# Transposed copies of x and the edge attributes as inputs, and one PSUM eviction moved from VectorE to ScalarE, in a four-layer graph network

### What is the reference?

```python
def _gin_conv(x, src, dst, wa, ba, wb, bb):
    agg = jax.ops.segment_sum(x[src], dst, num_segments=N_NODES)
    h = x + agg
    h = jnp.maximum(h @ wa + ba, 0.0)
    return h @ wb + bb
...
# one of three attention layers
h = h_in @ Wl
a = (h @ asl)[src_f] + (h @ adl)[dst_f] + ea_f @ (Wel @ ael)
...
x = _layernorm(x + _L0_gnn_ref(x, edge_index, edge_weight, ...), axis=-1)
x = _layernorm(x + _L1_gnn_ref(x, edge_weight, ...), axis=-1)
x = _layernorm(x + _L2_gnn_ref(x, ...), axis=-1)
x = _layernorm(x + _L3_gnn_ref(x, edge_index, edge_attr_128, ...), axis=-1)
```

### Which lines change?

The launch lays out two more arrays, `x_t` and `attr_t`, padded and transposed by group. The dense stage loads a tile of `x_t` in addition to x and no longer transposes x on TensorE nor copies it out of PSUM on ScalarE. The edge stage loads `attr_t` in place of the attributes; its transposes and ScalarE's copy go. The first attention rows (`h0`) leave PSUM by two ScalarE activations at the place of the dropped copy, no longer by two VectorE copies.

```diff
@@ dense_part
-            xt = sb("xt", [D, GN]); ...
+            xt = sb("xt", [D, 2, GN]); ...
 @block.sync
                     if live(k, u, 0, DG):
+                        wait(sp, s["pe_a"], i - 1)
+                        sp.dma_start(xt[:, u % 2], a["x_t"][bass.ds(i, 1)].rearrange("g d n -> d (g n)")).then_inc(arrivedt[u % 2], 16)
                         wait(sp, s["dve_r"], i - UN + 1)
 @block.tensor
-                    if live(k, u, 0, DG):
-                        pe.wait_ge(arrived[u], 16 * (k + 1))
-                        wait(pe, s["act_x3t"], i - 7)
-                        for j in range(G4):
-                            m = nc.tensor.transpose(p_x[:, j * D:(j + 1) * D], x[:, u, j, :], self.ident[:])
-                        m.then_inc(s["pe_xt"], 1)
...
                     if live(k, u, 0, DG):
-                        pe.wait_ge(s["act_xt"], i + 1)
+                        pe.wait_ge(arrivedt[u % 2], 16 * (2 * k + u // 2 + 1))
                         wait(pe, s["act_a"], i)
                         for b in range(2):
-                            m = nc.tensor.matmul(p_a[...], self.w1a[:], xt[:, b * 256:(b + 1) * 256], start=True, stop=True)
+                            m = nc.tensor.matmul(p_a[...], self.w1a[:], xt[:, u % 2, b * 256:(b + 1) * 256], start=True, stop=True)
...
                     if live(k, u, 7, DG):
                         pe.wait_ge(s["act_x3"], i - 6)
-                        pe.wait_ge(s["act_xt"], (i if not isinstance(i, int) else min(i, DG - 1)) + 1)
+                        wait(pe, s["act_x3t"], i - 7)
 @block.scalar
-                    if live(k, u, 0, DG):
-                        act.wait_ge(s["pe_xt"], i + 1)
-                        wait(act, s["pe_a"], i)
-                        nc.scalar.activation(xt[:], p_x[:], ACT.Copy).then_inc(s["act_xt"], 1)
+                    if live(k, u, 8, DG):
+                        act.wait_ge(s["pe_h0"], i - 7)
+                        self.stored(act, outh, k, u, 8)
+                        for b in range(2):
+                            m = nc.scalar.activation(h0[:, u % 2, 2 * b:2 * b + 2, :], p_h[:, b, 0:2 * XW].rearrange("p (b f) -> p b f", b=2), ACT.Copy)
+                        m.then_inc(s["act_h0"], 1)
 @block.vector
-                    rows_out(0)   (two copies of half of h0 each, with the waits that are now ScalarE's)
...
-                    rows_out(1)
@@ gin1_part
 @block.sync
-                        wait(sp, s["pe_e"], i - UN + 1)
-                            sp.dma_start(rows[:, u], v[bass.ds(i - 1, 1)].rearrange("g p j f -> p (g j) f")).then_inc(arrivede[u], 16)
+                        wait(sp, s["pe_r"], i - UN + 1)
+                        sp.dma_start(tr[:, u], a["attr_t"][bass.ds(i, 1)].rearrange("g d n -> d (g n)")).then_inc(arrivede[u], 16)
 @block.tensor
-                        for j in range(G4):
-                            t = nc.tensor.transpose(p_e[:, j * D:(j + 1) * D], rows[:, g, j, :], self.ident[:])
-                        t.then_inc(s["pe_e"], 1)
 @block.scalar
-                    if live(k, u, 1, AG):
-                        act.wait_ge(s["pe_e"], i)
-                        wait(act, s["pe_r"], i - 2)
-                        nc.scalar.activation(tr[:, (u - 1) % 2], p_e[:], ACT.Copy).then_inc(s["act_e"], 1)
 @block.vector
-                nc.vector.memset(rows[:, 0, 0, :], 0.0).then_inc(s["blank"], 1)
-                nc.vector.memset(rows[:, UN].rearrange("p b c -> p (b c)"), 0.0).then_inc(s["blank"], 1)
```

More of the change, by code:

```diff
@@ L753, in dense_part @@
             x = sb("x", [128, UN, G4, D])
-            xt = sb("xt", [D, GN]); ha = sb("ha", [D, GN // 2]); ht = sb("ht", [D, GN // 2]); hh = sb("hh", [D, 2, 2, GN])
+            xt = sb("xt", [D, 2, GN]); ha = sb("ha", [D, GN // 2]); ht = sb("ht", [D, GN // 2]); hh = sb("hh", [D, 2, 2, GN])
             h1 = sb("h1", [128, 2, G4, H])
@@ L765, in dense_part @@
             arrived = [sem(f"arrived{u}") for u in range(UN)]
+            arrivedt = [sem(f"arrivedt{u}") for u in range(2)]
             out2, out3, outx, outh = ([sem(f"{n}{u}") for u in range(2)] for n in ("out2_", "out3_", "outx_", "outh_"))
-            names = ("pe_xt", "act_xt", "pe_a", "act_a", "pe_b", "act_b", "pe_h1", "dve_h1", "pe_c", "act_c",
+            names = ("pe_a", "act_a", "pe_b", "act_b", "pe_h1", "dve_h1", "pe_c", "act_c",
                      "pe_o", "dve_r", "dve_inv", "act_rs", "dve_nb", "act_x1", "dve_v", "dve_inv2", "act_rs2",
-                     "dve_nb2", "act_x3", "pe_x3t", "act_x3t", "pe_h0", "dve_h0", "link1", "link2", "cleared")
+                     "dve_nb2", "act_x3", "pe_x3t", "act_x3t", "pe_h0", "act_h0", "link1", "link2", "cleared")
             s = {n: sem(n) for n in names}
@@ L787, in step @@
                     for lag, done, table, rows, sems in ((2, "dve_h1", self.t2, h1, out2), (5, "act_x1", self.t3, x1, out3),
-                                                         (7, "act_x3", self.x3, x3, outx), (9, "dve_h0", self.th[0], h0, outh)):
+                                                         (7, "act_x3", self.x3, x3, outx), (9, "act_h0", self.th[0], h0, outh)):
                         if live(k, u, lag, DG):
@@ L845, in step @@
                     if live(k, u, 0, DG):
-                        pe.wait_ge(s["act_xt"], i + 1)
+                        pe.wait_ge(arrivedt[u % 2], 16 * (2 * k + u // 2 + 1))
                         wait(pe, s["act_a"], i)
                         for b in range(2):
-                            m = nc.tensor.matmul(p_a[b * H:(b + 1) * H, 0:256], self.w1a[:], xt[:, b * 256:(b + 1) * 256], start=True, stop=True)
+                            m = nc.tensor.matmul(p_a[b * H:(b + 1) * H, 0:256], self.w1a[:], xt[:, u % 2, b * 256:(b + 1) * 256], start=True, stop=True)
                         m.then_inc(s["pe_a"], 1)
@@ L859, in step @@
                         pe.wait_ge(s["act_x3t"], i - 6)
-                        wait(pe, s["dve_h0"], i - 7)
+                        wait(pe, s["act_h0"], i - 7)
                         self.gat_rows(x3t, p_h, 0).then_inc(s["pe_h0"], 1)
@@ L917, in step @@
                         nc.scalar.activation(rs2[:, w], inv2[:, w], ACT.Sqrt).then_inc(s["act_rs2"], 1)
-                steps(act, DG, 7, step, 3)
+                steps(act, DG, 8, step, 3)
             @block.vector
@@ L928, in step @@
                     w3, w5 = (u - 3) % UN, (u - 5) % UN
[L930 to L937, removed]
                     def stats1(n):
@@ L961, in step @@
                         dve.wait_ge(s["pe_o"], i - 2)
+                        dve.wait_ge(arrived[w3], 16 * (k + (0 if u < 3 else 1)))
                         wait(dve, s["act_x1"], i - 4)
@@ L964, in step @@
                                                 x[:, w3].rearrange("p a b -> p (a b)"), ALU.add).then_inc(s["dve_r"], 1)
-                    rows_out(0)
                     if live(k, u, 3, DG):
@@ L998, in step @@
                     stats2(3)
-                steps(dve, DG, 8, step, 3)
+                steps(dve, DG, 6, step, 3)
     def select_group(self, m, k, u, lag, weight=None, tiles=range(G4)):
@@ L1060, in gin1_part @@
         mem, sb, ps = self.part("g1")
-        attr = a["edge_attr_128"]
-        tail = E - (AG - 1) * G4 * CE
-        assert 0 < tail < CE
         with mem:
@@ L1068, in gin1_part @@
             h1 = sb("h1", [128, 2, G4, H])
-            rows = sb("rows", [128, UN + 1, G4, D]); tr = sb("tr", [D, 2, GN])
+            tr = sb("tr", [D, UN, GN])
             pick = sb("pick", [128, 8, CHUNKS])
-            p_t = ps("p_t", (128, 2, 512)); p_x, p_e, p_r, p_a, p_b, p_h = (
-                ps(n) for n in ("p_x", "p_e", "p_r", "p_a", "p_b", "p_h"))
+            p_t = ps("p_t", (128, 2, 512)); p_x, p_r, p_a, p_b, p_h = (
+                ps(n) for n in ("p_x", "p_r", "p_a", "p_b", "p_h"))
             arrivedf = [sem(f"arrivedf{u}") for u in range(UN)]
@@ L1075, in gin1_part @@
             out2 = [sem(f"out2_{u}") for u in range(2)]; outb = [sem(f"outb_{u}") for u in range(2)]
-            names = ("pe_t", "pe_e", "pe_r", "pe_a", "pe_b", "pe_h", "act_e", "act_a", "act_b", "dve_s", "dve_r", "dve_e",
-                     "dve_h", "least", "blank", "first_e", "last_e", "mix", "blank_rows")
+            names = ("pe_t", "pe_r", "pe_a", "pe_b", "pe_h", "act_a", "act_b", "dve_s", "dve_r", "dve_e",
+                     "dve_h", "least", "mix", "blank_rows")
             s = {n: sem(n) for n in names}
@@ L1124, in step @@
                     v, w = (u - 1) % UN, (u - 1) % 2
-                    times = 16 * (k + (0 if u < 1 else 1))
                     if live(k, u, 1, AG):
@@ L1157, in step @@
                     if live(k, u, 2, AG):
-                        pe.wait_ge(s["act_e"], i - 1)
+                        pe.wait_ge(arrivede[(u - 2) % UN], 16 * (k + (0 if u < 2 else 1)))
                         wait(pe, s["dve_e"], i - 2)
                         for j in range(G4):
```

(12 more changed lines are left out.)

### What does the profiler show before the change?

The page is one execution under the profiler, slowest core; times in us unless marked ns, Lnnn a source line. Parts: engine busy times, 40 slices in busy tenths (PEclk is TensorE's granted clock), DMA queues, the critical chain, the costliest instruction groups (busy, mean ns, idle before and its releaser), DMA issues. The chain is left out here.

```text
span 3536.8 us, 70121 instructions
## 1 busy us (share of the span) xinstructions
PE 2946.6 (83%) x18625; PEld 2422.4 (68%) x18625; DVE 2677.1 (76%) x8976; ACT 2360.3 (67%) x6177; POOL 2132.9 (60%) x2195
## 2 busy tenths in 40 slices
PE   5997899969886997988466599997999978888893
PEld 3776777755553554545366599997999878788883
DVE  5997999985443885999677548776588778889994
ACT  3997898962322565788466567775587657877994
POOL 7777777737775774776377477403772047721677
PEclk9998999988997998999788898788999777876555
DMA  4768865445553554455477589766898568975552
GB/s 125 219 220 134 170 171 183 168 142 163 170 165 105 141 154 131 140 182 175 141 230 234 188 284 288 225 198 190 268 289 254 178 194 269 282 237 180 160 167 84
DMA packets 429483, 671.96 MB, mean 190 GB/s; under 512 B 80739, under 2 KB 167414, under 8 KB 429196
## 3 DMA queue, kind: packets, MB, share of 16 engines
q1 hardware_dynamic: 354764, 558.83, 50.2%
q0 software_dynamic: 69408, 107.46, 12.8%
q10 hardware_dynamic: 5024, 2.30, 0.3%
HBM read 376.96 MB, written 295.31 MB: 190 GB/s over the span
## 5 line engine op out<-in xcount | busy, mean ns | idle before, releaser
L662 POOL DMA_INDIRECT msgs<-t_gat,row_i x591 | 571.3, 967 | 572.4 <-POOLq L158 388.6
L2244 ACT ACTIVATE t_nnt<-t_p_nt,cxt 128x512 f32<-128x512 f32 x294 | 201.0, 684 | 307.6 <-PE t_p_nt L2124 305.1
L1769 PEld LDWEIGHTS t_p_q<-mean_col,t_nsq 128*128 128x128 f32 x2352 | 353.4, 230 | 6.4 <-issue 6.4
L1769 PE MATMUL t_p_q<-mean_col,t_nsq 128*128 128x1 f32 x2352 | 339.0, 265 | 4.5 <-ACT t_asd L2270 3.9
L2038 POOL DMA_INDIRECT out_rows<-t_x,own_i x197 | 201.4, 1022 | 209.6 <-ACT t_x L2294 154.4
L2124 PE MATMUL t_p_nt<-ident,t_nh 128*128 128x128 f32 x1176 | 223.7, 323 | 78.7 <-DMA t_nh<-t_gat 67.1
L654 POOL DMA_INDIRECT rg_ring<-t_x,row_i x197 | 197.7, 1004 | 106.0 <-issue 51.9
L654 POOL DMA_INDIRECT gc_ring<-t_x,row_i x197 | 191.1, 970 | 116.6 <-issue 59.8
L1762 PE MATMUL t_p_nh<-wx,t_nnt 128*128 128x132 f32 x1568 | 259.5, 316 | 1.2 <-DVE t_nhn L1783 1.1
L679 POOL DMA_INDIRECT dg_g_ring<-in_x,dst_i x197 | 189.9, 964 | 110.4 <-DVE g_xb L1237 55.8
L654 POOL DMA_INDIRECT g_ring<-t_h,row_i x197 | 193.9, 984 | 85.3 <-issue 59.1
(11 more groups left out here) (407 smaller groups left out, 8612.0 us busy)
## 6 DMA issues: line engine op xcount, KB each, us to landing
t_nh<-t_gat SPq DMA_DIRECT2D x294, 264.0 KB
t_gat<-t_nhn SPq DMA_DIRECT2D x196, 264.0 KB
t_x<-de_x SPq DMA_DIRECT2D x196, 256.0 KB
t_ah<-t_gat SPq DMA_DIRECT2D x150, 264.0 KB
t_x<-t_x SPq DMA_DIRECT2D x148, 256.0 KB, 4.0
t_gat<-t_ahn SPq DMA_DIRECT2D x100, 264.0 KB
t_gat<-de_h SPq DMA_DIRECT2D x98, 264.0 KB
de_x<-in_x SPq DMA_DIRECT2D x97, 256.0 KB
```

Source lines behind the costliest of these rows:

```text
L662: self.nc.gpsimd.indirect_dma_start(out=self.msgs[:, c, 0:width], out_offset=None, in_=table, in_offset=bass.IndirectOffsetOnAxis(ap=idx[: ...
L1769: last = self.nc.tensor.matmul(p_q[:, j:j + 1], sq[:, j * D:(j + 1) * D], self.mean_col[:], start=True, stop=True)
L2244: nc.scalar.activation(nnt[:, g % 2], p_nt[:], ACT.Identity, bias=bias).then_inc(act_nt, 1)
```

### How fast was the old version?

| | before |
|---|---|
| time, median of 3 runs | 3566.04 us |
| the profiled execution: time / span | 3538.57 / 3536.8 us |
| TensorE busy | 2946.6 us (83%) |
| VectorE busy | 2677.1 us (76%) |
| ScalarE busy | 2360.3 us (67%) |
| GpSimd busy | 2132.9 us (60%) |
| DMA moved | 671.96 MB, mean 190 GB/s |

### Did it help?

Run time went down by 1.3%.

The changed kernel took 3506.33 us in the median of three runs (3501.65 to 3509.73), against 3566.04 us: a ratio of 0.9865 (95% interval 0.9839 to 0.9891; the bare quotient of these two medians is 0.9833). The profiled execution took 3506.33 us, its span is 3504.5 us.

The account below looks back on a forecast made before the run. It took the dense stage to be bound by VectorE before and ScalarE after, the edge stage by GpSimd's gathers. Pitch +5, crowded stretch -8, start and tail -3, edge stage -2 gave -8 us: 3558 us, between 3534 and 3590 us.

Parts of the forecast that it names:

- The binding engine changes, the pitch hardly: Dense stage: ScalarE binds in place of VectorE, and the time per group goes from 6.84 to 6.8 to 7.0 us.
- the term of the pitch: Dense stage, undisturbed groups: -5 to +15 us over 98 groups, entered in the sum as +5 us.
- The eviction's price: ScalarE, dense stage: two evictions cost about 0.93 us a group, net +0.34 us after the 596 ns copy goes.
- VectorE's saving: VectorE, dense stage: it loses two evictions of 424 ns, 0.85 us per group.
- The transposed inputs: Dense stage: TensorE loses four mostly overlapping transposes, 0.64 us a group, and ScalarE its 596 ns copy.
- The crowded stretch: Dense stage from 300 us, beside the scatters: earlier requests give back some 10 us, added loads mostly fit; -8 us.
- Start and tail: Start and tail, put together at -3 us in the sum.
- The boundary and the edge stage: GpSimd idles 50.7 us at the boundary, so dense-stage gains count; its gathers bind the edge stage, put at -2 us.
- A shorter dense stage counts in full: Boundary of the stages: time saved in the dense stage counts whole, as GpSimd sat idle 50.7 us waiting for it.
- The edge stage's part: Edge stage: removing four transposes and the copy brings at most 5 us of GpSimd's waits, entered as -2 us.

Follow-up runs that it names:

- run 19: Not a label but a count: the kernel before, unedited, was run 19 times, 3552.87 us, beside the unaltered changed kernel, 3513.25 us, ratio 0.9869.

### Why was the prediction wrong?

**The cause of the outcome.** The pitch of the dense stage is the time from the start of one group of 512 nodes to the start of the next. VectorE set it before the change and still sets it after. The change takes two PSUM evictions a group off it, and the pitch falls from 6.96 to 6.55 us, 40 us over 97 pitches. GpSimd had idled 50.7 us at the end of the stage and now idles 9.6 to 15.8 us, so the gain reaches the end whole: the stage behind the edge stage starts 37 to 42 us sooner in two traces of the changed kernel. The time fell by 60 us between medians of three runs each, and by 40 us (3552.87 to 3513.25 us) where the kernel before was run 19 times. With the evictions back on VectorE and all else of the change kept, the pitch was 7.00 us and the ratio 0.9968 (0.9941 to 0.9995).

**The step that failed: "The binding engine changes, the pitch hardly".** I took ScalarE's busy time of 6.33 us a group, added 0.34 us, and had it bind at 6.8 to 7.0 us, so that the term of the pitch was +5 us in the sum; it was -40 us. (The pitch before that I set beside it, 6.84 us, was 0.12 us short of the 6.96 us that the timeline shows: it came from a count of instructions in 50 us, in which those cut by the edges count whole.) The run with one more eviction of 264 columns on ScalarE shows the error: busy 99.5% and a pitch of 6.57 us. ScalarE needed at most 6.3 us a group in the changed kernel (6.57 us less the 0.28 us from start to start that the added eviction takes), and had room that its busy share (97%) did not show. The rows of 450 to 550 us (PE, PEld, DVE, ACT, POOL, clock, DMA share, GB/s), before and after, have the engine that did not bind busier than the one that did:

```profile
450.00:550.00 100.00, 91.38 (x690) 72.50 (x688) 96.27 (x493) 91.70 (x231) 76.92 (x76) 1.00 0.66 178
```

```profile
450.00:550.00 100.00, 92.31 (x672) 69.66 (x672) 94.39 (x487) 97.12 (x260) 76.29 (x78) 1.00 0.89 231
```

Two terms made the error:

- The eviction's price. I took it from a 256-column activation of 473 ns. That one reads a bias column. A copy of 264 columns without one took 385 ns, and 474 ns when given one. Two in a row took 0.66 us, not 0.93 us, as the second starts while the first is ending. This timeline of the changed ScalarE shows it (start, us of the group):

```profile
607.52 0.47 ACT L880 ACTIVATE de_ht<-de_p_b,b1b 128x256 f32<-128x256 f32 x1
607.89 0.66 ACT L885 ACTIVATE de_h<-de_p_h 128x264 f32<-128x264 f32 x2
608.43 1.64 ACT L738 ACTIVATE de_x<-de_r,de_nb,de_rs 128x128 f32<-128x128 f32 x4
610.13 0.69 ACT L871 ACTIVATE de_hh<-de_p_c,b2a 128x512 f32<-128x512 f32 x1
```

- Busy time taken for need. The 0.47 us activation is followed after 0.37 us, the 0.66 us pair after 0.54 us, when work is queued. An engine that waits between instructions shows each one's full duration; one that is packed hides 0.1 us of each. With both the evictions and the old copy ScalarE did bind, at 6.78 us and 99.6% busy.

The Trainium skill's page "ScalarE: Activation LUTs", section "What ACT_TABLE_LOAD costs", gives 186 ns plus 0.833 ns a column for an activation with immediate scale and bias, 93 ns more for each pointer operand, and an overlap of about 93 ns back to back. By that formula 264 columns would take 406 ns, an estimate. The traces agree within some 20 ns: 385 ns, 89 ns more with the bias column, and 2 x 385 - 660 = 110 ns of overlap.

**VectorE's saving was mis-sized too, the other way.** I had 0.85 us, two durations of 424 ns. The pitch fell by 0.41 us. VectorE's timeline of the kernel before, around the evictions, and then of the changed one:

```profile
607.91 0.68 DVE L963 TENSOR_TENSOR de_r<-de_p_o,de_x 128x512 f32<-128x512 f32 x1
608.50 0.42 DVE L1781 COPY de_h<-de_p_h 128x264 f32<-128x264 f32 x1
608.84 0.68 DVE L968 TENSOR_TENSOR de_r<-de_r,bc 128x512 f32<-128x512 f32 x1
609.44 0.42 DVE L1781 COPY de_h<-de_p_h 128x264 f32<-128x264 f32 x1
609.78 0.15 DVE L732 SCALAR_TENSOR_TENSOR de_nb<-de_mv,de_rs 128x4 f32<-128x4 f32 x1
```

```profile
600.41 0.69 DVE L954 TENSOR_TENSOR de_r<-de_p_o,de_x 128x512 f32<-128x512 f32 x1
601.14 0.69 DVE L958 TENSOR_TENSOR de_r<-de_r,bc 128x512 f32<-128x512 f32 x1
601.75 0.15 DVE L732 SCALAR_TENSOR_TENSOR de_nb<-de_mv,de_rs 128x4 f32<-128x4 f32 x1
```

From the first add to the small shift it is 1.87 us before and 1.34 us after. An eviction gave back 0.34 us, its start-to-start time, where nothing waited behind it. The other stood between an add and the add that needs its result: there it had filled a wait, and the adds are now 0.73 us apart in place of 0.93 us, a saving of 0.20 us. The sum, 0.53 us, is still 0.12 us more than the pitch shows. Averaged over the groups from 450 to 650 us, it is 1.97 us before and 1.45 us after from the first add to the statistics, and 5.04 and 5.12 us for the rest of the step: the rest grew by 0.08 us, and why wasn't settled. One eviction put back on VectorE cost 0.24 to 0.32 us of pitch, in either place. That VectorE was the limit, and TensorE and ScalarE were not, more runs show: four more transposes a group left the pitch at 6.55 us, one more ScalarE eviction at 6.57 us, but one more VectorE copy of 285 ns made it 6.62 to 6.66 us, and reordering VectorE's small instructions, none removed, brought it to 6.35 us. The waits of 460 to 560 us agree: of VectorE each kernel has one line, before and then after (us in total, times, longest), and no wait for another engine:

```profile
DVE de_r L963 <- issue: 1.6, 4, 0.4
```

```profile
DVE de_r L954 <- issue: 1.5, 3, 0.5
```

Each is a gap about once in four groups in which nothing that the profile shows holds the engine.

The page "VectorE: DVE Perf Modes" of the Trainium skill, section "The DRAIN you can't avoid", says that an operation that isn't held starts before the one ahead is through, and that a semaphore after each costs nothing extra in a chain of copies. The first half agrees with the 0.34 us of a 0.42 us copy. The second doesn't carry over to these adds: a wait for the engine's own result made 0.73 us of what was 0.59 us before the next unrelated instruction.

**The transposed inputs: half of their role seen.** The prediction gave TensorE's 0.64 us no part in the sum, rightly, and set ScalarE's dropped copy of 0.596 us against the evictions. With the transposed inputs and the evictions on VectorE there was nearly no gain (ratio 0.9968). But with the evictions moved and the copy kept the pitch was 6.78 us and the ratio 0.995 (0.9925 to 0.9975), with ScalarE busy 99.6%: less than half of the whole.

**The crowded stretch: -8 us forecast, about 0 measured.** I expected the earlier request for the transposed tile to give back 10 us and the added traffic to fit in the free time. The dense stage's last attention matmul came 36 to 41 us sooner, which the pitch alone explains. Counted from 250 to 460 us, the groups lost 22.5 us beyond their undisturbed pitch before, and 26.0 and 17.8 us in two traces of the changed kernel, so this stretch gave nothing that can be told from the scatter. The waits for x became waits for the transposed tile and for stores of the attention rows, at a DMA share of 0.99 in 300 to 350 us for 0.80 before. Loading only a sixteenth of the transposed tile made the stage 7 to 12 us shorter; four buffers in place of two, 1 to 6 us.

**Start and tail: -3 us, about right.** The first activation of the dense stage came 1.8 to 2.1 us sooner, and from the last one to the last attention matmul it was 1.0 to 1.5 us less. But the first groups, while the pipeline fills, run faster than the later pitch in both kernels, and gained 4 to 6 us less than the pitch would have it.

**The boundary and the edge stage: right.** "A shorter dense stage counts in full" held, and 35 to 41 us of the 50.7 us were used. The edge stage's part, put at 2 us, is nil: the kernel with this stage alone changed had a ratio of 0.9998 (0.9974 to 1.0022).

### What carries over to other kernels?

What an instruction costs a full engine is its start-to-start time beside its neighbours, not its duration: read the timeline around it, and see whether it stands in a wait of the engine for its own result, where it is partly free and its removal brings less. A busy share near 97% does not say that an engine binds: here VectorE bound at 94 to 95%, and most of its idle time, 3.6 of 5.2 us in 100, was gaps of some 35 ns before instructions that need the result of the one ahead, while ScalarE at 97% did not bind. Work moved onto an engine that has such slack can be free. One more copy of the instruction on each engine in turn, in a run each, tells which one binds, if the copy does not stand in such a wait. Where an engine binds with short dependent chains, let two chains alternate before moving work off it.

### What did the runs show of the hardware that was not expected?

- In the edge stage TensorE's clock gave back the work taken from it. With the attribute transposes removed it ran 874 instructions for 1039 in 800 to 1030 us, was busy 210.9 us for 209.5 us, and its mean granted clock was 0.77 for 0.89 of the 2.4 GHz level: with only the two levels of 1.2 and 2.4 GHz, it spent more of the stage at 1.2 GHz. The Trainium skill's page "TensorE: Matmul & The Clock Gate", section "What's actually happening", says that the throttled state is the default and that activity releases it; these rows agree.
- ScalarE evicts 264 float32 columns from PSUM in 385 ns where VectorE takes 423 ns; from start to start it is 0.28 us in a pair, and 0.34 us.
- At the level of one execution, the later stages differ by some 20 us in the same kernel (2428.5 and 2448.3 us behind the same gather), as much as half of the effect studied here; a marker right behind the changed stages was the sharper measure.
